# A decoder layer on one core: two programs made one, with the last expert and the mixture's preparation placed beside other work

**Profiler page.** The page is one execution under the profiler, slowest core; times in us unless marked ns, Lnnn a source line. Parts: engine busy times, 40 slices in busy tenths (PEclk is TensorE's granted clock), DMA queues, the critical chain, the costliest instruction groups (busy, mean ns, idle before and its releaser), DMA issues.

```text
span 1200.1 us, 13318 instructions
## 1 busy us (share of the span) xinstructions
PE 1032.8 (86%) x4880; PEld 818.1 (68%) x4888; DVE 808.5 (67%) x1192; ACT 435.4 (36%) x620; POOL 468.6 (39%) x306
## 2 busy tenths in 40 slices
PE   3899998889988982332799999999999999999996
PEld 3677776667666752212588878788887888878884
DVE  4544996799689878663465676767667576576555
ACT  3222334434443432323242433434333343334231
POOL 2133342345144411112353645346443465445450
PEclk9899999999898986555899999999999999999999
DMA  7100100120012001105212222131221312212200
GB/s 271 35 19 10 52 28 9 45 79 27 10 44 79 18 1 40 48 1 200 90 66 101 81 85 101 66 137 66 99 101 66 136 66 71 95 66 101 95 16 35
DMA packets 40703, 82.72 MB, mean 69 GB/s; under 512 B 2752, under 2 KB 14016, under 8 KB 40640
## 3 DMA queue, kind: packets, MB, share of 16 engines
q1 hardware_dynamic: 32240, 77.16, 18.3%
q10 hardware_dynamic: 8400, 4.72, 1.3%
HBM read 73.49 MB, written 8.39 MB: 68 GB/s over the span
## 4 chain that ended last, share of the span: by engine, by line
PE 46%; DVE 4%; ACT 1%; POOL 1%; issue 0%; DMA 0%; DVEq 0%; SPq 0%; ACTq 0%
PE f_h L107 8%; PE f_h L109 8%; PE f_h L108 8%; PE f_h L1743 5%; PE f_y L107 4%; PE f_y L109 3%; PE f_y L108 3%; PE f_z_sum L109 1%; PE f_z_second L108 1%; PE f_z_sum L107 1%; PE f_z_second L107 1%; PE f_z_sum L108 1%; PE f_z_second L109 1%; DVE f_zm L1639 1%; PE f_aux L107 1%; PE f_aux L108 1%
## 5 line engine op out<-in xcount | busy, mean ns | idle before, releaser
L1616 DVE TENSOR_TENSOR f_gated<-f_silu,f_weightT 128x512 f32<-128x512 f32 x88 | 101.9, 1158 | 180.1 <-ACT f_silu L1455 180.0
L1351 POOL TENSOR_TENSOR f_up_lo<-f_up_raw,f_up_hi 128x1280 fp32r<-128x1280 f32 x44 | 131.3, 2985 | 106.9 <-ACT f_up_hi L1396 106.9
L1363 POOL TENSOR_TENSOR f_act<-f_act 128x512 f32<-128x512 f32 x44 | 58.4, 1328 | 220.4 <-DVE f_act L1622 220.4
L107 PE MATMUL f_h<-f_xT_hi,f_up_hi 128*128 128x512 f32 x352 | 138.4, 393 | 0.0
L108 PE MATMUL f_h<-f_xT_hi,f_up_lo 128*128 128x512 f32 x352 | 137.5, 391 | 0.0
L109 PE MATMUL f_h<-f_xT_lo,f_up_hi 128*128 128x512 f32 x352 | 137.3, 390 | 0.0
L1455 ACT ACTIVATE f_silu<-f_h 128x512 f32<-128x512 f32 x88 | 51.9, 590 | 212.5 <-PE f_h L1743 210.6
L107 PE MATMUL ring<-w_hi,xT_hi 128*128 128x512 f32 x256 | 106.1, 415 | 0.0
L108 PE MATMUL ring<-w_hi,xT_lo 128*128 128x512 f32 x256 | 105.4, 412 | 0.0
L109 PE MATMUL ring<-w_lo,xT_hi 128*128 128x512 f32 x256 | 104.8, 409 | 0.0
L1356 POOL TENSOR_TENSOR f_down_lo<-f_down_raw,f_down_hi 128x640 fp32r<-128x640 f32 x44 | 83.1, 1890 | 8.2 <-ACT f_down_hi L1403 8.2
(11 more groups left out here) (240 smaller groups left out, 2448.0 us busy)
## 6 DMA issues: line engine op xcount, KB each, us to landing
f_up_raw<-in_stream_up SPq DMA_DIRECT2D x44, 640.0 KB, 4.2
f_down_raw<-in_stream_down SPq DMA_DIRECT2D x44, 320.0 KB, 2.9
f_x<-x_scratch SPq DMA_DIRECT2D x8, 1024.0 KB, 5.7
x_tok<-in_x SPq DMA_DIRECT2D x4, 1024.0 KB, 5.8
w_raw<-in_w SPq DMA_DIRECT2D x4, 1024.0 KB, 5.2
x_scratch<-scaled_x SPq DMA_DIRECT2D x8, 512.0 KB, 3.9
out<-f_x SPq DMA_DIRECT2D x8, 512.0 KB, 3.2
xT_raw<-in_xT ACTq DMA_DIRECT2D x14, 256.0 KB, 2.7
```

Of the source, the lines that this page charges most:

```text
L107: pe.matmul(out, lhs_hi, rhs_hi, start=start, stop=False)
L1351: pool.tensor_tensor(up_lo[:, n % 2, :], up_raw[:, n % 2, :], up_hi[:, n % 2, :].bitcast(F32), ALU.subtract).then_inc(up_lo_ready, 1)
L1363: pool.tensor_tensor(act[:, 2, :], act[:, 0, :], act[:, 1, :], ALU.add).then_inc(sum_ready, 1)
L1616: dve.tensor_tensor(gated[:, choice, :], silu[:, choice, :], weightT[:, b % 2, choice, :], ALU.mult)\
```

**Timings so far.**

| | us |
|---|---|
| median of 3 runs | 1203.63 (1201.1 to 1209.18) |
| profiled execution, its own time | 1201.87 |
| its span, first to last instruction | 1200.1 |
| PE busy | 1032.8 (86%), 4880 instructions |
| DVE busy | 808.5 (67%) |
| POOL busy | 468.6 (39%) |
| ACT busy | 435.4 (36%) |
| mean granted clock of PE | 0.929 |

**Task.**

```python
# 1 attention: 16 heads of 32, state carried over chunks of 64 tokens
q, k = elu(rope(x@Wq.T + bq)) + 1, elu(rope(x@Wk.T + bk)) + 1
S = S + k_chunk.T @ v_chunk;  Z = Z + k_chunk.sum()
out = sigmoid(g) * (q_chunk @ S) / (q_chunk @ Z + 1e-6);  x = LN(x + out @ Wo.T + bo)
# 2 experts: batch element e has expert e; two quantised layers
s = sqrt(max|x| / max|w|) per channel
h = round(x/s/xs) @ round(w*s/ws).T * xs * ws.T          # clipped to +-127
x = LN(x + quantised_linear(silu(gate) * up, w2))
# 3 mixture: 2 of 8 adapters of rank 16 per token, hidden 1408
h1 = x@w1.T + x@A1.T@B1.T*2;  h3 = x@w3.T + x@A3.T@B3.T*2
out += weight_e * (silu(h1)*h3 @ w2.T + adapter of it);  x = LN(x + out)
```

**Change tried.** All is one program with one block. SBUF is laid out by hand: a class `Region` takes tensors at fixed offsets, and a region used by attention or the experts is given to the mixture's tensors later (`over`). The mixture's `up` weights lie over attention's v and gate weights, batch 1's and 3's operands over the experts' tensors. PSUM is shared too: `h` is the attention's state banks, `z` its numerator banks, `y` is `ring2` and `ring3`, and what stands beside the mixture's tiles uses `ring0` and `ring1` alone. Names lose the `f_`: `f_xT` is now `fT`, `f_act` `hid`, `f_gated` and `f_silu` both `swish` (weighted in place), `f_pick` `hot`, `small` `tiny`.

The order changes in five places (`last_section` below is PE's). (1) Batch 0's preparation stands in attention tiles 14 and 15 (`last_section` is tile 15). (2) Expert 2's second layer ends in the mixture's first two tiles. (3) Expert 3's first layer stands beside tiles of batch 0 and its second beside tiles of batch 2. (4) The start is in quarters of a weight, with the bias later. (5) `numerators` does both halves in one call, alternating.

```diff
+def prepare_phase(b, f, late):
+    if b == 0 and (f, late) in ((5, 1), (6, 0)):
+        return f - 5
+    step = 2 * (f - (5 if b == 1 else 7)) + late
+    return step if b + 1 < B and (2 if b == 0 else 0) <= step <= 7 else None
+def expert_beside(b, f, late):
+    return {
+        (0, 0, 0): (2, 1, (SW, WT0)), (0, 0, 1): (2, 1, OX[:2]), (0, 1, 0): (2, 1, OX[2:]),
...
+        (2, 4, 0): (3, 1, (SW, WT0)), (2, 4, 1): (3, 1, OX[:2]), (2, 5, 0): (3, 1, OX[2:]),
+    }.get((b, f, late))
...
+            def last_section(b, t):
+                q_transposed(b, t)
+                update_state(b, t, 0)
+                adapters_in(0, 0)
+                update_state(b, t, 1)
+                channel_rows(b - 1, 1)
+                numerators(b, t)
+                adapters_in(0, 1)
+                att_transposed(b, t)
+                output(b, t)
+                up_base(0, 0)
+                transposed(b - 1, 1, 0)
+                rows_transposed(0, 0)
+                masks_transposed(0)
+                up_base(0, 1)
+                rows_transposed(0, 1)
+                weights_transposed(0, 0)
+                weights_transposed(0, 1)
...
-                up(n, 0)
-                up(n, 1)
-                if b + 1 < B:
-                    prepare(b + 1, f)
+                for i in range(2):
+                    if n:
+                        up_base(n, i)
+                    up_first(n, i)
+                beside(b, f, 0)
                 for one in PIECES.get(n, []):
                     piece(*one)
-                second(n, 0)
-                second(n, 1)
+                beside(b, f, 1)
+                second_up(n, 0)
+                second_up(n, 1)
...
-                for g in range(NG):
-                    last = pe.matmul(n_ps[rows_c, g // 2, (g % 2) * GE:(g % 2 + 1) * GE],
+                for g in range(NG):
+                    for c in range(2):
+                        rows_c = slice(c * CS, (c + 1) * CS)
+                        last = pe.matmul(n_ps[rows_c, g // 2, (g % 2) * GE:(g % 2 + 1) * GE],
...
+                for c in range(KT):
+                    if i >= 3:
+                        sp.wait_ge(w_lo_ready, KT * (i - 3) + c + 1)
+                    sp.dma_start(staging[i % 3][:, c, :], wT[i][bass.ts(c, P), :]).then_inc(w_loaded[i][c], 16)
```

2246 lines of the change are left out of this document (1258 added, 988 removed).

**Effect.** Run time went down by 5.4%.

| | us |
|---|---|
| kernel before, median of 4 runs | 1205.31 (1201.1 to 1209.18) |
| changed kernel, median of 4 runs | 1141.03 (1136.99 to 1141.94) |
| ratio | 0.946, 95% interval 0.942 to 0.950 |
| profiled execution of the changed kernel | 1141.0, span 1139.2, mean granted clock 0.94 |

A forecast was written before the change was run, and what follows sets the result against it. PE and DVE shared the limit in attention with experts, a serial chain bound the 159.5 us transition, PE alone the mixture. 1201.9 - 116 + 12.7 + 9 - 8 - 4 = 1095.6, say 1096 us; range 1068 to 1128.

The forecast's parts named there:

- Term 3: Mixture, mostly batch 0: PE waits made by the joined expert work, 9 us, bounds 0 and 35.
- 133 of about 162: it fits on average: Mixture batch 0: DVE busy 133 of about 162 us with expert 3's work added, so below PE on average.
- The bound of 35: Mixture batch 0: far bound of the waits, 35 us, if every added DVE microsecond were a stall.
- batches 1 and 3 should keep 12.5 us a tile: Mixture batches 1 and 3: sign expected in the new profile, tile time unchanged at 12.5 us.
- one dip, at 440 to 480 us: From the last attention tile on: granted clock near 1.00, with one dip at most around 440 to 480 us.
- the third rival: Mixture batch 0: PE idles as in the old transition, clock falls to 1.2 GHz level, 1233 us; chance 2%.
- Term 1: Transition from attention to mixture: second tile's first product at 481 instead of 597.1 us, 116 us earlier.
- The second rival: Last attention section: preparation, expert and attention don't overlap, mark near 503 instead of 481, 1118 us; chance 12%.
- Term 2: Mixture: PE work of expert 3 and the end of expert 2 joins the path, 12.7 us added.
- Terms 4 and 5: Program start in quarters of a weight, 8 us gained; attention numerators with both halves alternating, 4 us gained.
- The fourth rival: Attention: numerator halves overlap in all tiles, 9 us beyond the 4, and start gives 2 more, 1085 us; chance 15%.
- First rival: Mixture batch 0: DVE becomes the bound, added work stretched beside POOL, waits 34 instead of 9, 1121 us; chance 15%.

The follow-up runs named there:

- the version with all chains later: Changed kernel with all steps of the joined work placed anew, most expert 3 steps half a tile to a tile later, batch 1 spread; 1143.2 us, ratio 0.949.
- the third version: Changed kernel with batch 1 spread, numerators in the old order, steps moved for known waits and the wait for `qx` filled; 1117.1 us, ratio 0.926.

**Why the prediction was wrong, step by step.**

**Term 3, the waits in the mixture, failed.** It was 9 us, with 35 as the far bound. By the batches the mixture lost 57.9 us; with 12.7 of work and 11.2 gained by the products' spacing, waits and falls of the clock come to 56.4: PE's idle time grew by 33.5, and 22.9 are left for slower work. Two steps of it were wrong:

- "133 of about 162: it fits on average" is true (121 of 177 measured) and says little. The bound of 35 assumed that at worst DVE's added time is idle time of PE. But a wait here is the way of a link round two or three engines, and PE meets it in a queue worked off in order, whoever is late. Expert 3 costs 43.2 - 11.8 = 31.4 us that way, of which runs show DVE's length (7.5), POOL's scaling (4.6 at its place), the table loads of the roots (5.2, or 3.6 without the part that also went by itself) and the falls of the clock behind two waits (3.5), with overlaps; the rest isn't split.
- The preparation of batches 1 to 3 was given no term at all: the plan's change from one step a tile to two a tile was read as a move of the same work, and "batches 1 and 3 should keep 12.5 us a tile" followed. Without expert 3 the batches are longer than the kernel before's, at the new spacing of products, by 12.5 (with the end of expert 2), 6.6 and 6.5 us. Spreading the steps in batch 1 gave 5.9 of its 7.3 us back; for batches 0 and 2 no run separates this cost.

Both share one error: I took PE's 99% as a sign that nothing could make it wait, where the steps had stood far enough apart for it. With one step a tile, batch 1 is at 99% again (149.2 of 151.1 us).

**The clock.** I expected one dip, at 440 to 480 us, and priced a fall only in the third rival, for a PE busy 42%. In fact the clock, with PE busy 91 to 97% of a batch, fell for some microseconds behind eight of nine single waits of 2 to 5 us. Filling six of the waits gave 3.5 us behind two and nothing behind four.

**Term 1, the transition, -116: right in mechanism, 7.6 too much.** The stretch from the last `q_transposed` to the mark shrank by 108.4. 3.2 us of the miss lie ahead of 438.7, where DVE had done the last state mask; behind it DVE was busy 33.8 us instead of the 27.5 of the sum. Part of that is the port: clamping 128x1024 took 3.25 us beside POOL's 2.92 us subtraction and 0.69 alone:

```profile
454.33 3.25 DVE L1417 TENSOR_SCALAR scaled_x<-scaled_x 128x1024 f32<-128x1024 f32 x1
...
469.46 0.69 DVE L1417 TENSOR_SCALAR scaled_w<-scaled_w 128x1024 f32<-128x1024 f32 x1
```

The second rival (mark 22 us later) didn't happen.

**Term 2, +12.7:** not measured by itself; no run contradicts it.

**Terms 4 and 5, -8 and -4: near in size, 2.8 us too much.** The second tile's transposes came 6.4 us earlier; the next three tiles of batch 0 gave 4.2 us more, of which the alternating order is some 1.5 (0.5 a tile). The eleven tiles with experts took 1.5 us longer, so 9.2 of 12 stayed. The fourth rival's mechanism, that halves in different columns of the array overlap ("TensorE: Matmul & The Clock Gate", Part 3: Packing small matmuls, of the Trainium skill), is there in every tile at full clock (1.12 us), and worth nothing between the first and the last tile's transposes as a whole (391.5 against 391.1 us in turn).

**First rival (DVE becomes batch 0's bound by the shared port, 1121):** the port's stretching is there (0.78 against 3.16 us), and "GPSIMD Engine Reference", 1. Specifications, of the Trainium skill names the shared interfaces, but DVE did not become the bound; it delayed single links.

**Not in the prediction at all:** the products' spacing, -11.2 us. It was luck: without it the miss would have been 56 us.

**What to carry to other kernels.**

A stage in which the bounding engine is 99% busy is not a place where work can be hidden for the price of its instructions: cost each joined step by the way of its links (producer's queue, hop, consumer's queue), and leave about a full tile between a link and its consumer on the bounding engine. Batch 1 bears this out; the version with all chains later shows that it isn't enough where the moved steps meet others. Look in each queue for what stands ahead of the late instruction; the engine named in the wait is often not the one that is late. Move one step for one wait and look again: all chains moved by rule gave +2 us, in spite of batch 1's gain, where the third version, with batch 1 spread, the old order of the numerators and mostly moves for one known wait each, came to -24.

**What was unexpected of the hardware.**

- Products of 128x512 with the same operand shapes follow each other after 12.50/55 = 0.2273 us in one SBUF layout, 0.2255 in another and 0.2225 in a third, at granted clock 1.00 throughout.
- Seventeen useless products ahead of a wait of 4.0 us kept the clock at 1.00 where it had been 0.50 and 0.67, and the two tiles round it took 32.0 us instead of 34.0.
- Behind a wait of 3.2 us of TensorE, at the same place of the program, the granted clock was 1.00 in one kernel and 0.61 in another that differs only in the batch ahead of it.
- Four products for rows 0 to 63 followed by four for rows 64 to 127 took 1.62 us where they stand together, 2.2 when other work lay between, 1.12 when alternating.
